# Experts of a two-layer kernel: the weights' split placed in the stage before, and gated ranks turned four tiles at a time

## The chip, the cores and the metric

The kernel runs on one core of one Trainium2 chip. The metric is the time of one execution on the device, in microseconds, as the median of several runs. The engines are TensorE (PE in the profile, its weight loads PEld), VectorE (DVE), ScalarE (ACT), GpSimd (POOL) and SyncE (SP), which here issues the transfers. They run side by side and wait for one another through semaphores.

## The reference

Four blocks follow one another on an input of 4 x 256 tokens with 512 features, each as `x = x + layernorm(block(layernorm(x)))`: a selective scan (Mamba), a base projection with gated low-rank experts, a second state-space mixer with 128 heads, and a quantized feed-forward block. The change touches the end of the first block and the second:

```python
base = jnp.einsum('bsd,od->bso', x, W_base) + b_base
gate = jax.nn.softmax(xf @ W_gate.T, axis=-1)
thr = jax.nn.sigmoid(xf @ W_thr + b_thr[0]) * MAX_THRESHOLD
adapted = gate - thr[:, None]
selected = (adapted >= 0).astype(x.dtype)
w = adapted * selected
w = w / wsum                      # wsum: the sum of w, 1 where it is 0
h = jnp.einsum('nd,erd->ner', xf, A_w)        # 8 experts of rank 16
moe = jnp.einsum('ner,ne,eor->no', h, w, B_w) * SCALING
return base + moe.reshape(base.shape)
```

Eight experts of rank 16 make 128 ranks, so one token's gated ranks fill one column of 128 once they are turned (transposed).

## The kernel before

Tokens are 1024, in 8 tiles of 128 (`MT = 8`), the 512 features 4 pieces of 128 (`KD = 4`). Every matrix product in full precision is made of three (`mm3`, line 76): both operands are split into a high part, rounded to the type that TensorE takes fast, and a low part, the rest; the products high x high, high x low and low x high are added in a bank of PSUM. To split a weight costs one copy, `wh = round(ws)`, and one subtraction, `wl = ws - wh`.

The kernel is a row of blocks, one for each stage; a block ends when all engines have finished it. Inside a block each engine has its own list of instructions, written out by hand, and takes them strictly in order. Two blocks matter.

**The projection stage**, `out_proj_and_norm` (line 672). SyncE loads the weights in four pieces into two buffers `op_ws`, the eight tiles of x and, for the next stage, the experts' weights `ex_ws` (lines 722 to 731). ScalarE rounds (`weights_high`), GpSimd subtracts (`weights_low`). TensorE makes tiles 0 to 3 together and then tiles 4 to 7 one by one, turning normalized tiles between (lines 796 to 806). For each tile m the loops of the other engines do, in this order: VectorE the statistics of the product, those of x of the tile before, the shift (line 886) and the normalized tile before (line 892); ScalarE the roots, the normalization (line 827) and the high part of a turned tile (line 832); GpSimd the addition to x (line 747). GpSimd waits once for all of x, ahead of its `low(5)` (line 742).

**The experts' stage**, `experts_and_norm` (line 924). It begins with the split of the experts' weights, 4 pieces of 128x650: ScalarE makes the four high parts (line 1100), VectorE two low parts (line 1125) and GpSimd two (line 1001). TensorE waits for all of them and then makes, for 8 tiles, the ranks and gates (`rank`), and the base of 4 tiles (`base`), in four banks `ex_pa`. Meanwhile VectorE makes the gates of all tiles and multiplies the ranks by them (`gates`, `ex_hg`). Then comes the loop over tiles. TensorE:

```python
for m in range(MT):
    if m + 1 < MT:
        turn_hw(m + 1)     # line 1037: turn the gated ranks of tile m+1
    up(m)                  # line 1041: add the experts' part of tile m to its base
    if m + 4 < MT:
        base(m + 4)        # in the bank that tile m left
    if m >= 3:
        turn(m - 3)        # line 1048: turn the normalized tile
```

`up(m)` takes the turned ranks from `ex_hT`, to which ScalarE copies them from the bank `ex_pk` (line 1076). ScalarE's order for one m is: this copy, two roots, `norm_o` (1085), a root, `scaled` (1092), `x_high` (1096). VectorE's is: `biased` (1162, takes `ex_pa` out of its bank and adds the bias), the statistics (1157), those of x of the tile before, `invert_o`, `normed` (1182), `second`, `x_low` (1191). GpSimd's is `add_x(m)` (993) and `weighted(m - 1)` (997). Behind the loop stands `mixer_steps`, the next block.

## Time and profile before

| | us |
|---|---|
| median of 3 runs | 2636.84 (2635.39 to 2639.63) |
| the profiled execution | 2640.62 |
| its span in the profile | 2638.8 |
| TensorE, VectorE, ScalarE, GpSimd busy in the span | 2313.2, 1935.8, 1479.5, 1270.1 |
| projection stage | from 618.4 |
| experts' stage | from 693.5 |
| the block behind it | from 783.1 |

The span is one execution seen by the hardware profiler. A row of the timeline gives the start in the span, the length, the engine, the line of the program, and what is written from what; the brackets at its end tell how long the engine had stood idle and which instruction released it. An instruction's start and the end of the one before on its engine may overlap by a tenth of a microsecond. A line such as 78 to 80 is that of the helper `mm3`, so matmuls are told apart by the tiles that they write.

### The profile page before, as it was taken

Reading aid. Unit: us, or ns where it says so; the run is one execution under the profiler, and the core shown is the slowest. Engines: PE = TensorE matmul, PEld = TensorE weight load, DVE = VectorE, ACT = ScalarE, POOL = GpSimd, SP = SyncE. Lnnn points to the kernel's source line nnn. Section 1 sums busy time; section 2 is a strip of 40 time slices with the busy share of each in tenths; the row PEclk is TensorE's granted clock in tenths of the full one; section 3 lists DMA queues with packets and bytes.
Section 4 is the critical chain, followed back from the end, with each engine's and each line's share of the span. In section 5 each row is a group of like instructions: output and inputs, shape, how many; then the busy total and the mean of one; then the engine's idle time right before and its main releaser. Section 6 shows DMA issues by size and latency. Waiting matters only on the chain. (4 is left out here: it accounts for less than half of the span.)

```text
span 2638.8 us, 34072 instructions
## 1 busy us (share of the span) xinstructions
PE 2313.2 (88%) x11172; PEld 1668.5 (63%) x11172; DVE 1935.8 (73%) x3129; ACT 1479.5 (56%) x3119; POOL 1270.1 (48%) x806
## 2 busy tenths in 40 slices
PE   5967676667756999999999999999999999779997
PEld 4532222224535677777777777777777777569996
DVE  4559998996454895685776775866866957688777
ACT  2344444444333885785866866966956857642221
POOL 1119888895232572463553643643634624442212
PEclk9988998998877999999999999999999999799999
DMA  2021030002003331322322322312312313301010
GB/s 81 26 81 49 0 111 16 0 0 84 17 32 100 102 109 57 95 92 64 103 69 72 112 72 67 118 57 79 121 52 81 107 57 95 102 25 49 25 49 33
DMA packets 112756, 175.47 MB, mean 66 GB/s; under 512 B 9617, under 2 KB 77585, under 8 KB 111569
## 3 DMA queue, kind: packets, MB, share of 16 engines
q1 hardware_dynamic: 112592, 173.42, 20.6%
q8 instruction: 87, 1.43, 0.2%
q14 instruction: 77, 0.62, 0.1%
HBM read 166.97 MB, written 6.42 MB: 66 GB/s over the span
## 5 line engine op out<-in xcount | busy, mean ns | idle before, releaser
L78 PE MATMUL mg_pb<-xTh,mg_wh 128*128 128x512 f32 x1152 | 479.8, 416 | 16.9 <-POOL mg_wl L1475 16.9
L1485 POOL TENSOR_TENSOR mg_y<-mg_hT,mg_sg 128x512 f32<-128x512 f32 x128 | 187.9, 1468 | 598.9 <-DVE mg_hT L1721 598.9
L79 PE MATMUL mg_pb<-xTl,mg_wh 128*128 128x512 f32 x1152 | 454.3, 394 | 0.0
L80 PE MATMUL mg_pb<-xTh,mg_wl 128*128 128x512 f32 x1152 | 452.8, 393 | 0.0
L667 PE MATMUL ss_y<-ss_pr,cst 128*128 128x512 f32 x512 | 279.7, 680 | 124.6 <-POOL ss_pr L649 124.5
L1669 DVE SCALAR_TENSOR_TENSOR mg_hT<-mg_pb,mg_cw,mg_hT 128x510 f32<-128x510 f32 (+2 forms) x432 | 318.7, 742 | 31.3 <-ACT mg_hT L1841 22.6
L649 POOL TENSOR_TENSOR ss_pr<-o,ss_bc 128x1024 f32<-128x1024 f32 x128 | 301.7, 2373 | 46.8 <-DVE o L618 25.5
L1696 DVE TENSOR_TENSOR mg_m<-mg_gb,mg_cb 128x384 f32<-128x384 f32 x512 | 265.7, 550 | 72.2 <-ACT mg_gb L1891 67.9
L667 PEld LDWEIGHTS ss_y<-ss_pr,cst 128*128 128x128 f32 x512 | 99.3, 211 | 305.4 <-POOL ss_pr L649 224.0
L549 ACT ACTIVATE ss_da<-dt,ss_na 128x510 f32 (+1 forms) x256 | 165.9, 680 | 207.9 <-DVE o L618 207.9
L78 PEld LDWEIGHTS mg_pb<-xTh,mg_wh 128*128 128x128 f32 x1152 | 217.5, 189 | 76.1 <-issue 19.2
L80 PEld LDWEIGHTS mg_pb<-xTh,mg_wl 128*128 128x128 f32 x1152 | 217.6, 189 | 51.3
L79 PEld LDWEIGHTS mg_pb<-xTl,mg_wh 128*128 128x128 f32 x1152 | 218.2, 189 | 38.6
L1891 ACT ACTIVATE mg_gb<-mg_nd 128x256 f32<-128x256 f32 x512 | 189.8, 371 | 54.6 <-DVE mg_nd L1714 54.5
L618 DVE TENSOR_TENSOR_SCAN o<-ss_da,ss_dbx 128x1024 f32<-128x1024 f32 x96 | 215.6, 2274 | 0.0
L1885 ACT ACTIVATE mg_gb<-mg_abc,mg_tabs 128x128 f32<-128x128 f32 x512 | 183.1, 358 | 23.4 <-DVE mg_m L1696 22.4
L1475 POOL TENSOR_TENSOR mg_wl<-mg_ws,mg_wh 128x1024 fp32r<-128x1024 f32 x72 | 177.5, 2466 | 6.0
L78 PE MATMUL mg_tb<-mg_wogh,mg_yh 128*128 128x512 f32 x448 | 180.0, 402 | 0.0
L79 PE MATMUL mg_tb<-mg_wogl,mg_yh 128*128 128x512 f32 x448 | 177.1, 395 | 0.0
L80 PE MATMUL mg_tb<-mg_wogh,mg_yl 128*128 128x512 f32 x448 | 177.0, 395 | 0.0
L1571 PE MATMUL mg_py<-mg_m,mg_hc 128*64 128x256 f32 x1024 | 166.5, 404 | 8.5 <-DVE mg_m L1696 8.3
L1745 DVE SCALAR_TENSOR_TENSOR o<-mg_tb,mg_rs,o 128x512 f32<-128x512 f32 x56 | 41.8, 747 | 179.5 <-PE mg_tb L80 179.5
(312 smaller groups left out, 5243.9 us busy)
## 6 DMA issues: line engine op xcount, KB each, us to landing
mg_abc<-acs_rows SPq DMA_DIRECT2D x256, 256.0 KB, 3.5
mg_ws<-in_w_in SPq DMA_DIRECT2D x72, 512.0 KB, 4.0
ss_bc<-bc_rows SPq DMA_DIRECT2D x16, 1024.0 KB, 6.4
mg_wos<-in_w_out SPq DMA_DIRECT2D x64, 256.0 KB, 3.7
ff_ws<-in_w SPq DMA_DIRECT2D x7, 1024.0 KB, 4.7
x<-in_x SPq DMA_DIRECT2D x16, 256.0 KB, 5.2
ip_ws<-in_w_in SPq DMA_DIRECT2D x8, 512.0 KB, 3.6
ff_w2s<-in_w SPq DMA_DIRECT2D x7, 512.0 KB, 5.9
```

The costliest lines, as they stand in the source:

```text
L78: pe.matmul(out, lhs[0], rhs[0], start=start, stop=False)
L79: pe.matmul(out, lhs[0], rhs[1], start=False, stop=False)
L80: return pe.matmul(out, lhs[1], rhs[0], start=False, stop=stop)
L618: dve.tensor_tensor_scan(hh[n % RH], da[n % DA][:], src[:].rearrange("p a t -> p (a t)"), 0.0, ALU.mult, ALU.add).then_inc(s_h, 1)
L649: pool.tensor_tensor(pr[n % 2][:], two(hh[n % RH]), row(NST + n), ALU.mult).then_inc(s_pr, 1)
L667: i = pe.matmul(yb[:, a * HALF:(a + 1) * HALF], ident, pr[n % 2][:, a, :], start=False, stop=n == NST - 1)
L1475: pool.tensor_tensor(wl[s % 2][:], ws[:], wh[s % 2][:].bitcast(F32), ALU.subtract).then_inc(s_lo, 1)
L1485: pool.tensor_tensor(yb[:, p % RING, t], hT[s % 2][:, t], sg[s % 2][:, t], ALU.mult).then_inc(s_y2, 1)
L1669: i = dve.scalar_tensor_tensor(out=d3, in0=s3, scalar=w[:, TAPS - 1 - k:TAPS - k], in1=d3, op0=ALU.mult, op1=ALU.add)
L1696: dve.tensor_tensor(mm[u % 4][:], gb[u % 2][:, 0:BLK], cbt[:, u // 2, :], ALU.mult).then_inc(s_m, 1)
L1885: act.activation(gb[u % 2][:, 2 * P:BLK], abc[(BATCH * p + b) % 3][:, hh, P:SEQ], ACT.Exp, bias=tabs[g % 2][:, 2, 2 * b, 2 * q + hh:2 * q ...
L1891: act.activation(gb[u % 2][:, 0:2 * P], nd[u % 4][:], ACT.Exp, scale=1.0 if by_dve(p, b) else -1.0).then_inc(s_e, 1)
```

## The change

Four things are done.

1. The split of the experts' weights is placed in the projection stage. In the iterations m = 2 to 5 of the tile loops ScalarE makes one high part at the end of its iteration, and GpSimd one low part behind its addition to x. The tensors `ex_wh` and `ex_wl` are therefore allocated before that stage and handed on. The experts' stage begins without a split, and TensorE without a wait for one.
2. To have room for them, the two weight buffers `op_ws` of the projection stage lie inside x (tiles 0 to 3), and its small statistics inside `sz`. SyncE loads x's tiles 4 to 7 early, then the remaining weights and `ex_ws`, and tiles 0 to 3 only when all low parts are made. The small tensors of the step weights (`st_w`) are allocated outside the scope of x.
3. The gated ranks of four tiles are turned into one bank `ex_pk` (128x512), twice, ahead of the loop, and ScalarE copies each bank with one instruction, also ahead of its loop.
4. `up(m)` waits for the copy of its four tiles and takes a quarter of it.

```diff
-        ws = [sb(c, f"op_ws{i}", [P, 2, DM]) for i in range(2)]
+        ex_ws, ex_wh, ex_wl = ex_w
+        ws = [x[:, 2 * i:2 * i + 2, :] for i in range(2)]
...
+        small = sz[:, 0, 0:21 * MT].rearrange("p (n m) -> p n m", m=MT)
...
                     if j == 1:
-                        for m in range(MT):
+                        for m in range(HT, MT):
                             sp.dma_start(x[:, m, :], x_tok[:, m, :]).then_inc(s_x, 16)
-                        sp.dma_start(ex_ws[:], I["w_ex"]).then_inc(s_x, 16)
+                sp.dma_start(ex_ws[:], I["w_ex"]).then_inc(s_x, 16)
+                sp.wait_ge(s_wl, HT)
+                for m in range(HT):
+                    sp.dma_start(x[:, m, :], x_tok[:, m, :]).then_inc(s_x, 16)
...
                     if m < 2:
                         low(6 + m)
+                    elif m < 2 + KD:
+                        k = m - 2
+                        pool.wait_ge(s_exh, k + 1)
+                        pool.tensor_tensor(ex_wl[:, k, :], ex_ws[:, k, :], ex_wh[:, k, :].bitcast(F32), ALU.subtract
+                                           ).then_inc(s_exl, 1)
+                pool.wait_ge(s_exl, KD)
...
+                def expert_weights_high(k):
+                    if k == 0:
+                        act.wait_ge(s_wl, HT)
+                        act.wait_ge(s_x, 16 * (MT + 1))
+                    act.activation(ex_wh[:, k, :], ex_ws[:, k, :], ACT.Copy).then_inc(s_exh, 1)
...
                     if m >= 2:
                         x_high(m - 2)
+                    if 2 <= m < 2 + KD:
+                        expert_weights_high(m - 2)
...
-        hT = [sb(c, f"ex_hT{i}", [P, P]) for i in range(2)]
+        hT = [sb(c, f"ex_hT{i}", [P, 4 * P]) for i in range(2)]
...
-                for i, k in enumerate((2, 3)):
-                    pool.wait_ge(s_wh, k + 1)
-                    pool.tensor_tensor(wl[:, k, :], ex_ws[:, k, :], wh[:, k, :].bitcast(F32), ALU.subtract
-                                       ).then_inc(s_wlp, 1)
...
-                def turn_hw(m):
-                    pe.wait_ge(s_hw, m + 1)
-                    if m >= 2:
-                        pe.wait_ge(s_hT, m - 1)
-                    pe.transpose(pk[m % 2][:, 0:P], hg[:, m, 0:NE * ER], ident).then_inc(s_ht, 1)
+                def turn_hw(i):
+                    pe.wait_ge(s_hw, 4 * i + 4)
+                    for m in range(4):
+                        last = pe.transpose(pk[i][:, m * P:(m + 1) * P], hg[:, 4 * i + m, 0:NE * ER], ident)
+                    last.then_inc(s_ht, 1)
 
                 def up(m):
-                    pe.wait_ge(s_hT, m + 1)
-                    pe.matmul(pa[m % 4][:], hT[m % 2][:], bw[:], start=False, stop=True).then_inc(s_base, 1)
+                    pe.wait_ge(s_hT, m // 4 + 1)
+                    r = slice(m % 4 * P, (m % 4 + 1) * P)
+                    pe.matmul(pa[m % 4][:], hT[m // 4][:, r], bw[:], start=False, stop=True).then_inc(s_base, 1)
...
-                pe.wait_ge(s_wlv, 2)
-                pe.wait_ge(s_wlp, 2)
...
                 turn_hw(0)
+                turn_hw(1)
                 for m in range(MT):
-                    if m + 1 < MT:
-                        turn_hw(m + 1)
                     up(m)
...
-                def copied(m):
-                    act.wait_ge(s_ht, m + 1)
-                    if m >= 2:
-                        act.wait_ge(s_base, m - 1)
-                    act.activation(hT[m % 2][:], pk[m % 2][:, 0:P], ACT.Copy).then_inc(s_hT, 1)
+                def copied(i):
+                    act.wait_ge(s_ht, i + 1)
+                    act.activation(hT[i][:], pk[i][:], ACT.Copy).then_inc(s_hT, 1)
...
-                for k in range(KD):
-                    act.activation(wh[:, k, :], ex_ws[:, k, :], ACT.Copy).then_inc(s_wh, 1)
...
+                copied(0)
+                copied(1)
                 for m in range(MT + 3):
                     if m < MT:
-                        copied(m)
                         root(0, mv[0][:, m, 1:2], m)
...
-                for k in range(2):
-                    dve.wait_ge(s_wh, k + 1)
-                    dve.tensor_tensor(wl[:, k, :], ex_ws[:, k, :], wh[:, k, :].bitcast(F32), ALU.subtract
-                                      ).then_inc(s_wlv, 1)
```

Three places show how instructions move. The first is GpSimd's list in the second half of the projection stage (`x` is the addition to x, `op_yl` the low part of an activation), before:

```order
L742 TENSOR_TENSOR op_yl<-xc,op_yh 128x1024
L747 TENSOR_TENSOR x<-x,o 128x512 x6
L718 UNCONDITIONAL_BRANCH
L983 UNCONDITIONAL_BRANCH
L1001 TENSOR_TENSOR ex_wl<-ex_ws,ex_wh 128x650 x2
```

and now:

```order
L750 TENSOR_TENSOR op_yl<-xc,op_yh 128x1024
L755 TENSOR_TENSOR x<-x,o 128x512
L769 TENSOR_TENSOR ex_wl<-ex_ws,ex_wh 128x650
L755 TENSOR_TENSOR x<-x,o 128x512
L769 TENSOR_TENSOR ex_wl<-ex_ws,ex_wh 128x650
L755 TENSOR_TENSOR x<-x,o 128x512
L769 TENSOR_TENSOR ex_wl<-ex_ws,ex_wh 128x650
L755 TENSOR_TENSOR x<-x,o 128x512
L769 TENSOR_TENSOR ex_wl<-ex_ws,ex_wh 128x650
L755 TENSOR_TENSOR x<-x,o 128x512 x2
L723 UNCONDITIONAL_BRANCH
```

The branches are the border of the blocks: four subtractions stand before it, between additions to x, where two stood behind it.

The second is ScalarE's list in the experts' loop, from the copy of tile 2's turned ranks on (`ex_sd` are the roots, `o` the normalization, `ex_h` the scaled tile, `xTh` the high part of the turned tile), before:

```order
L1076 ACTIVATE ex_hT<-ex_pk 128x128
L1080 ACTIVATE ex_sd<-ex_mv,eps 128x1 x2
L1085 ACTIVATE o<-o,ex_shift,ex_inv 128x512
L1080 ACTIVATE ex_sd<-ex_ms,eps 128x1
L1092 ACTIVATE ex_h<-o,ex_inv 128x512
L1076 ACTIVATE ex_hT<-ex_pk 128x128
```

and now, from the beginning of the loop on:

```order
L1088 ACTIVATE ex_hT<-ex_pk 128x512 x2
L1092 ACT_TABLE_LOAD
L1092 ACTIVATE ex_sd<-ex_mv,eps 128x1
L1097 ACTIVATE o<-o,ex_shift,ex_inv 128x512
L1092 ACTIVATE ex_sd<-ex_mv,eps 128x1 x2
L1097 ACTIVATE o<-o,ex_shift,ex_inv 128x512
L1092 ACTIVATE ex_sd<-ex_ms,eps 128x1
```

The copy stands once in every iteration before, behind all of ScalarE's work on the tile ahead, and now twice in all, in front of the loop. The third is TensorE's list from the end of the first four bases on, before:

```order
L80 MATMUL ex_pa<-ex_wh,xTl 128x512
L1037 MATMUL ex_pk<-cst,ex_hg 128x128 x2
L1041 MATMUL ex_pa<-ex_bw,ex_hT 128x512
L78 MATMUL ex_pa<-ex_wh,xTh 128x512
L79 MATMUL ex_pa<-ex_wl,xTh 128x512
```

and now:

```order
L80 MATMUL ex_pa<-ex_wh,xTl 128x512
L1052 MATMUL ex_pk<-cst,ex_hg 128x128 x8
L1058 MATMUL ex_pa<-ex_bw,ex_hT 128x512
L78 MATMUL ex_pa<-ex_wh,xTh 128x512
L79 MATMUL ex_pa<-ex_wl,xTh 128x512
```

All eight turns now stand ahead of the first experts' part (`ex_bw`), and none inside the loop.

## Rows read from the trace of the kernel before

**Rows 1.** The windows view: busy time and granted clock of stretches

```profile
core 0: us, PE busy (x) PEld busy (x) DVE busy (x) ACT busy (x) POOL busy (x), PEclk, DMA share, GB/s
693.00:699.00 6.00, 0.09 (x1) 0.12 (x1) 1.75 (x3) 2.65 (x4) 3.20 (x2) 0.50 0.55 174
699.00:724.00 25.00, 24.74 (x147) 22.34 (x148) 6.70 (x29) 3.72 (x6) 2.94 (x8) 0.94 0.00 1
810.00:1000.00 190.00, 172.82 (x902) 130.61 (x903) 142.48 (x242) 137.01 (x307) 100.42 (x70) 0.94 0.33 101
```

**Rows 2.** The waits view of 693 to 783 us: us in total, times, longest

```profile
PEld ex_pa L1041 <- ACT ex_hT L1076: 16.5, 7, 4.7
```

**Rows 3.** Timeline, head of the experts stage: start, length, instruction, idle before

```profile
693.47 2.65 ACT L1100 ACTIVATE ex_wh<-ex_ws 128x650 fp32r<-128x650 f32 x4 [1.03 <-PEq L718]
...
698.91 0.55 PE L78 MATMUL ex_pk<-ex_wh,xTh 128*128 128x256 f32 x1 [7.09 <-POOL ex_wl L1001]
```

**Rows 4.** Timeline, TensorE and ScalarE, first line 1041, later turn and copy

```profile
723.08 0.38 PE L1037 MATMUL ex_pk<-cst,ex_hg 128*128 128x128 f32 x2
723.72 1.13 PE L1041 MATMUL ex_pa<-ex_bw,ex_hT 128*128 128x512 f32 x2 [0.26 <-ACT ex_hT L1076]
...
744.17 0.60 PE L1048 MATMUL ex_tb<-cst,ex_h 128*128 128x128 f32 x4
...
744.81 0.60 ACT L1096 ACTIVATE xTh<-ex_tb 128x512 fp32r<-128x512 f32 x1
```

**Rows 5.** Timeline, VectorE and TensorE, tiles 5 and 6 of the loop

```profile
753.91 0.69 DVE L1162 TENSOR_TENSOR o<-ex_pa,ex_bb 128x512 f32<-128x512 f32 x1 [1.60 <-PE ex_pa L1041]
...
758.75 0.69 DVE L1191 TENSOR_TENSOR xTl<-ex_tb,xTh 128x512 fp32r<-128x512 f32 x1 [0.93 <-ACT xTh L1096]
...
758.93 2.07 PE L1041 MATMUL ex_pa<-ex_bw,ex_hT 128*128 128x512 f32 x2 [3.98 <-ACT ex_hT L1076]
...
761.04 0.69 DVE L1162 TENSOR_TENSOR o<-ex_pa,ex_bb 128x512 f32<-128x512 f32 x1 [1.60 <-PE ex_pa L1041]
```

**Rows 6.** Timeline, VectorE, tiles 0 and 1 of the loop

```profile
724.96 0.69 DVE L1162 TENSOR_TENSOR o<-ex_pa,ex_bb 128x512 f32<-128x512 f32 x1 [4.56 <-PE ex_pa L1041]
...
729.77 0.69 DVE L1162 TENSOR_TENSOR o<-ex_pa,ex_bb 128x512 f32<-128x512 f32 x1 [2.45 <-PE ex_pa L1041]
```

**Rows 7.** Timeline, VectorE and GpSimd, tile 4 of the loop, and tile 7's beginning

```profile
746.79 0.69 DVE L1162 TENSOR_TENSOR o<-ex_pa,ex_bb 128x512 f32<-128x512 f32 x1 [0.66 <-PE ex_pa L1041]
...
748.34 0.66 DVE L1157 BATCH_NORM_STATS2 ex_st<-x 128x6 f32<-128x512 f32 x1
...
752.41 1.27 POOL L993 TENSOR_TENSOR x<-x,o 128x512 f32<-128x512 f32 x1
...
768.16 0.69 DVE L1162 TENSOR_TENSOR o<-ex_pa,ex_bb 128x512 f32<-128x512 f32 x1 [1.60 <-PE ex_pa L1041]
```

**Rows 8.** Timeline, the projection stage on four engines

```profile
638.56 3.03 POOL L736 TENSOR_TENSOR op_wl<-op_ws,op_wh 128x1024 fp32r<-128x1024 f32 x1 [1.45 <-ACT op_wh L814]
...
652.34 2.39 POOL L742 TENSOR_TENSOR op_yl<-xc,op_yh 128x1024 fp32r<-128x1024 f32 x1 [3.34 <-ACT op_yh L819]
...
667.63 0.29 ACT L823 ACTIVATE op_sd<-op_mv,eps 128x1 f32<-128x1 f32 x1 [1.58 <-DVE op_mv L873]
...
670.29 0.16 DVE L886 SCALAR_TENSOR_TENSOR op_shift<-op_mv,op_inv 128x1 f32<-128x1 f32 x1
...
671.35 1.29 POOL L747 TENSOR_TENSOR x<-x,o 128x512 f32<-128x512 f32 x1 [2.08 <-ACT o L827]
...
675.25 1.11 PE L791 MATMUL op_tb<-cst,o 128*128 128x128 f32 x4 [2.43 <-DVE o L892]
```

**Rows 9.** The view of tile ex_ws, GpSimd's subtraction: ns min/median/max

```profile
L1001 POOL TENSOR_TENSOR ex_wl<-ex_ws,ex_wh x2: 1551/1618/1685, 695.6 to 697.2; 128x650 fp32r<-128x650 f32 x2
```

**Rows 10.** Timeline, VectorE, a subtraction beside GpSimd's and one alone

```profile
624.55 2.54 DVE L868 TENSOR_TENSOR op_yl<-xc,op_yh 128x1024 fp32r<-128x1024 f32 x1 [1.36 <-ACT op_yh L819]
...
641.43 1.25 DVE L868 TENSOR_TENSOR op_yl<-xc,op_yh 128x1024 fp32r<-128x1024 f32 x1 [2.10 <-ACT op_yh L819]
```

**Rows 11.** The page's DMA issues: count, KB each, us to landing

```profile
x<-in_x SPq DMA_DIRECT2D x16, 256.0 KB, 5.2
```

More of the change, by code:

```diff
@@ L137, in build @@
             with scope() as c_xt:
-                with scope() as c_x:
+                with scope() as c_st, scope() as c_x:
                     with scope() as c1:
@@ L152, in build @@
                         ex_ws = sb(c_x, "ex_ws", [P, KD, DM + NE * ER + GW], side="right")
-                        out_proj_and_norm(nc, sem, clear_stages, spare, sb, banks, I, xc, sz, o, x, xT, ex_ws, cst, eps,
+                        ex_w = (ex_ws, sb(c_x, "ex_wh", [P, KD, DM + NE * ER + GW], F32R, side="right"),
+                                sb(c_x, "ex_wl", [P, KD, DM + NE * ER + GW], F32R, side="right"))
+                        out_proj_and_norm(nc, sem, clear_stages, spare, sb, banks, I, xc, sz, o, x, xT, ex_w, cst, eps,
                                           x_tok)
@@ L682, in out_proj_and_norm @@
         yl = [sb(c, f"op_yl{i}", [P, 2 * HALF], F32R) for i in range(2)]
-        st = [sb(c, f"op_st{i}", [P, MT, 6]) for i in range(2)]
-        mv = [sb(c, f"op_mv{i}", [P, MT, 2]) for i in range(2)]
-        sd = [sb(c, f"op_sd{i}", [P, MT]) for i in range(2)]
-        inv = [sb(c, f"op_inv{i}", [P, MT]) for i in range(2)]
-        shift = sb(c, "op_shift", [P, MT])
+        small = sz[:, 0, 0:21 * MT].rearrange("p (n m) -> p n m", m=MT)
+        st = [small[:, 6 * i:6 * i + 6, :].rearrange("p s m -> p (s m)").rearrange("p (m s) -> p m s", s=6) for i in range(2)]
+        mv = [small[:, 12 + 2 * i:14 + 2 * i, :].rearrange("p s m -> p (s m)").rearrange("p (m s) -> p m s", s=2)
+              for i in range(2)]
+        sd, inv = [small[:, 16 + i, :] for i in range(2)], [small[:, 18 + i, :] for i in range(2)]
+        shift = small[:, 20, :]
         ob = banks(c, "op_b", 6)
@@ L696, in out_proj_and_norm @@
         s_t, s_xhi, s_xlo = sem("op_turned"), sem("op_x_hi"), sem("op_x_lo")
+        s_exh, s_exl = sem("op_ex_w_hi"), sem("op_ex_w_lo")
         def bank(m):
@@ L929, in experts_and_norm @@
     with ExitStack() as c:
-        wh = sb(c, "ex_wh", [P, KD, DM + N2], F32R)
-        wl = sb(c, "ex_wl", [P, KD, DM + N2], F32R)
+        _, wh, wl = ex_w
         st_ws, st_wh, st_wl = st_w
```

25 lines of the change are left out of this document (12 added, 13 removed).

## The prediction

> **What bounds the kernel now.** I read the busy time by stage first, then the waits of the experts stage, then its timeline engine by engine. The kernel runs stage after stage, each in a block of its own that ends when every engine has finished; so what a stage loses is lost for the whole kernel, and two stages are touched here: the projection (618 to 693 us) and the experts (693 to 783 us). The first six microseconds of the experts stage hold one matmul, at a granted clock of 0.50 [rows 1]. In the waits of that stage TensorE's weight load waits 16.5 us, in 7 waits, for ScalarE's copy of `hT` [rows 2]. Two places, then: the head of the stage and the loop over eight tiles.
>
> The head: ScalarE begins the stage at 693.47 by rounding the experts' weights (four copies, 2.65 us), then VectorE and GpSimd subtract, and TensorE's first matmul stands at 698.91, released by GpSimd's subtraction [rows 3]. The loop: TensorE cannot add the experts' part of tile m+1 (line 1041) before ScalarE has copied its turned ranks, and that copy stands in ScalarE's queue behind all the normalization of tile m, which waits for VectorE, which waits for TensorE. The last iterations show the ring whole: VectorE takes tile 5 from its bank at 753.91, lowers an earlier tile at 758.75, TensorE starts line 1041 at 758.93 after waiting 3.98 us for the copy, needs 2.07 us for it, and VectorE takes tile 6 at 761.04, a period of 7.13 us [rows 5].
>
> **The change, part by part.**
>
> *The split moved out of the head.* TensorE's first rank matmul then has nothing in front of it but the block's start. ScalarE's first instruction runs at 693.47, so I put TensorE at 693.5 instead of 698.91: 698.91 - 693.5 = **5.4 us gained** [rows 3]. The first matmuls run at 1.2 GHz in both cases: the clock is at 0.50 in the wait [rows 1], and the engine has also little to do before the stage's end, so the slow matmuls move along and cost nothing new. (If they were full speed, see the rivals.) VectorE's two subtractions go too; nothing waited for them alone.
>
> *The split put into the projection stage.* ScalarE gets four copies of some 0.7 us (2.65 / 4 [rows 3]), each behind the turned tile's copy in an iteration; it is idle 1.58 us there, behind that copy (667.63) [rows 8], so they are hidden. GpSimd gets four subtractions of 128x650; one took 1.55 to 1.69 us [rows 9]. Its queue has 2.08 us of idle time before the next addition to x (671.35) [rows 8]: hidden on GpSimd itself, with 0.4 us left. If that cover were gone, an addition would come late and each iteration would be longer by the excess.
>
> What they could disturb is VectorE. A 128x1024 subtraction on VectorE took 2.54 us while GpSimd worked on SBUF beside it and 1.25 us alone [rows 10]. The first new GpSimd subtraction follows the addition of tile 2, which ends where the idle time before 671.35 begins, 671.35 - 2.08 = 669.27; so it lies from there to about 670.85, and VectorE's one-column product of two SBUF operands (`op_shift`, 670.29) lies inside it [rows 8]. No row shows such a small operation beside GpSimd; it is between not delayed (0) and held until GpSimd ends (0.55). Only the first iteration matters: from then on all of VectorE's work is later by the same amount, and the next three subtractions end before the products. And it is on the path: the turn of tile 3 at 675.25 waits for VectorE's `o`, and the last projection tile follows that turn on TensorE [rows 8]. I take **0.5 us lost**, since the 2.54 us row is the nearest.
>
> The Trainium skill has this as a rule: SBUF — State Buffer, section "SBUF: two separate sides", says that a VectorE operation with two SBUF inputs and a GpSimd operation share a port pair as an exclusive lock, and the loser waits for the whole instruction. The trace agrees for the large subtraction, and by the rule the small product waits too, so the term is 0.5; without it the term is 0 and the forecast half a microsecond lower.
>
> *The transfers.* Staging inside x puts only four x tiles ahead of the third weight transfer, so it can only land earlier. The other four x tiles now wait for the last `op_wl`, which ends at 638.56 + 3.03 = 641.6 [rows 8]. Four issues of half a microsecond and the 5.2 us that an x transfer takes to land [rows 11] end near 649. GpSimd wants all of x before its `op_yl` at 652.34 [rows 8]: 3 us of slack. The small statistics inside sz are written after sz's last reader of that part and change no instruction. Cost **0**.
>
> *Four turned tiles in a bank.* Eight transposes and two copies replace eight and eight. Before, the first line 1041 starts 0.64 us after the first transpose (723.72 - 723.08) [rows 4]. Now the copy waits for four transposes (0.60 us, by the row of line 1048) and takes the 0.60 us of a 128x512 copy (line 1096), with less than 0.1 us of handing over: 1.25. So **0.6 us lost**, once. The second copy and the table load for the square root must be done before the first root is wanted; VectorE takes tile 0 only at 724.96 [rows 6], 1.24 us behind that start, and has the statistics to make first, so I count nothing for them.
>
> *The loop without the ring.* Now TensorE waits for its bank alone, and the loop's period is the longest of three others.
> - TensorE's own: take the period of tile 0, 729.77 - 724.96 = 4.81, less the single transpose that stood before line 1041 [rows 6] (two of them took 0.38 us [rows 4], and their steps overlap, so I take 0.1): 4.7 us. It holds for tiles 0 to 2, in which TensorE still has four matmul tiles to make up.
> - VectorE with ScalarE: VectorE's queue ends tile m with `xTl`, released by ScalarE's `xTh`, 758.75 - 753.91 = 4.84 us after it began, and 0.69 us long [rows 5]. The next tile can begin at 5.5 us. This stands in both kernels, since it doesn't pass through the copy.
> - GpSimd: in tile 4, begun at 746.79, the addition to x starts at 752.41 and ends 6.89 us after the beginning; the statistics of x that wait for it are taken 1.55 us into the next tile (748.34 - 746.79) [rows 7]. So the period can't be under 6.95 - 1.55 = 5.4 us once `xTl` is in the loop.
>
> The time from the beginning of tile 0 to that of tile 7 was 768.16 - 724.96 = 43.2 us [rows 6, 7]. Now: tiles 0 to 2 in two periods of 4.7 = 9.4; from tile 2 to 4, the addition to x holds the statistics until 6.95 us after tile 2 began, and the tile after that one begins 5.5 - 1.55 = 3.95 us behind them, 10.9; then three periods of 5.5 = 16.5. Together 36.8: **6.4 us gained**. TensorE's slow clock in the late tiles (2.07 us for line 1041) is then off the path. The bounds are 5.5 us (VectorE's operations, now beside GpSimd's, delayed by 0.1 to 0.2 a tile) and 7.0 us (periods of 5.4 and 4.6). The tail behind tile 7 has the same order, so it moves as a whole.
>
> **Sum:** -5.4 + 0.5 + 0.6 - 6.4 = -10.7 us. The profiled execution took 2640.62 us, with a span of 2638.8, and lies 3.8 us above the median of the runs; it would be 2629.9, and the median 2636.84 - 10.7 = **2626.1 us**. What this kernel's runs can tell from no change is about 0.2%, or 5.3 us (the three runs spread over 4.2 us).
>
> **The rivals.**
> - *The loop keeps its period.* If what bounds a tile late in the loop is the chain of VectorE, ScalarE and GpSimd, at 7.1 us, and the copy only happens to end with it, only the head is gained: -5.4 + 0.5 + 0.6 = -4.3, 2632.5 us, within the 0.2%. For it: those engines' rows fill the period densely. Against it: VectorE idles 1.60 us for line 1041 in the late tiles [rows 5], and that line's row names the copy. 8%.
> - *TensorE starts the stage at 2.4 GHz.* It would have stood still for under 2 us, where it now stands 7.1 us [rows 3]. From 699 to 724 us, in which TensorE is busy throughout, the granted clock is 0.94 [rows 1]: 0.06 x 25 = 1.5 us of full speed are missing, and would be saved: 2624.6. Against it: behind the last projection tile TensorE's list has only turns in that stage. 12%.
> - *GpSimd's new work costs all four times.* Each subtraction holding VectorE for its whole 1.6 us gives 6.4 instead of 0.5: -10.7 + 5.9 = -4.8, 2632 us; half of that, 2629. For it, rows 10; against it, the places of the products as worked out above. 6%.
> - *Slower: TensorE spends more of the mixer at half clock.* The mixer starts 11 us earlier against whatever sets the clock. From 810 to 1000 us the granted clock is 0.94 on average [rows 1], so some 0.12 of 190 us, 23 us, go at half of it, and each such microsecond costs 0.5. To end 5.3 us above the median, 16 us must be lost, so 32 us more at half clock than now. Against it: every instruction from the block boundary on has the same order and the same waits before it. 2%.
> - *The change does the moving but a part of it is undone elsewhere* (x late for `op_yl`): 3 us of slack before it costs anything, and each microsecond behind it costs one. It would have to be 14 us late to cancel the gain. 2%.
>
> **How the numbers follow.** The forecast has 70%, with its own range from 2624 to 2628.5 (the bounds of the loop, 0 to 0.55 for the port, a microsecond for the scatter of a median). The full-speed start takes the range down to 2622, the cheaper half of the GpSimd rival takes it up to 2630.5, and I leave the head-only case outside. Faster by over 0.2% (under 2631.6): the forecast 0.70, the full-speed start 0.12, the cheap half of the GpSimd case 0.03, and 0.03 of the cases that lie at the edge (head only, x late), 0.88. Within 0.2%: the rest of head only, of GpSimd and of x late, 0.09. Slower: the half-clock case and a very late x, 0.03.
>
> **What would show it.** TensorE's first `ex_pk` matmul within 0.2 us of the stage's start, and no subtraction of `ex_wl` in the stage; two `ex_hT` copies of about 0.6 us; only the first line 1041 matmul waiting for ScalarE; VectorE's additions (`o` from `ex_pa`) 4.7 us apart at first, about 6.2 once, and 5.5 at the end; the projection stage as long as before to within 0.6 us; a span of the two stages shorter by 10 to 11 us and everything behind unchanged. I am wrong if the late periods stay near 7 us, if the projection stage grows by more than a microsecond, or if TensorE waits at the head for something hidden now by the split.

## The result and the profile after

The changed kernel takes 2626.94 us (median of 6 runs, 2625.1 to 2627.43); the kernel before, run beside it, 2638.24 us (6 runs, 2635.09 to 2640.43). The ratio is 0.9957, with a 95% interval of 0.9944 to 0.9970: 11.3 us faster, and by the interval between 7.9 and 14.8 us. The forecast was 2626.1 us. The profiled execution took 2627.43 us with a span of 2625.6.

The two stages, from the profiles (a stage begins with the first SyncE DMA issue in it; "to tile 0" is the time from there to VectorE's first addition `o` from `ex_pa`, the loop runs from that to the eighth):

| | projection | to tile 0 | loop | tail | experts in all |
|---|---|---|---|---|---|
| before | 75.02 | 31.50 | 43.20 | 14.94 | 89.64 |
| after | 76.46 | 26.92 | 36.59 | 14.92 | 78.43 |
| difference | +1.4 | -4.6 | -6.6 | 0 | -11.2 |

The spans differ by 13.2 us. Of that, 2.5 us lie ahead of the projection stage, in work that the change does not touch (this point lies between 612.8 and 618.4 us in the profiles of this study), and 0.9 behind the experts. What is the change's own is -11.2 + 1.4 = -9.8 us.

First the head. The timeline on TensorE, its weight load and SyncE at the start of the experts stage, in the columns of [rows 3]:

```profile
692.37 0.33 SPq L992 DMA_DIRECT2D ex_bt<-in_b_thr  x1
692.37 0.29 PEld L78 LDWEIGHTS ex_pk<-ex_wh,xTh 128*128 128x128 f32 x1 [2.05 <-issue]
692.40 0.55 PE L78 MATMUL ex_pk<-ex_wh,xTh 128*128 128x256 f32 x1 [1.68 <-PEq L723]
```

The first matmul no longer waits for a subtraction; it stands 0.03 us behind the stage's start, and had idled 1.68 us before it in place of 7.09 [rows 3]. In the kernel before, the same distance was 5.45 us.

Next the hand-over to line 1058 (line 1041 before), from the same view:

```profile
716.78 1.03 PE L1052 MATMUL ex_pk<-cst,ex_hg 128*128 128x128 f32 x8
717.41 1.09 ACT L1088 ACTIVATE ex_hT<-ex_pk 128x512 f32<-128x512 f32 x2 [7.63 <-PE ex_pk L1052]
...
718.06 1.13 PE L1058 MATMUL ex_pa<-ex_bw,ex_hT 128*128 128x512 f32 x2 [0.25 <-ACT ex_hT L1088]
```

From the first transpose to the first of the matmuls that need the copy it takes 1.28 us, against 0.64 before [rows 4]. The first tile pays this and no other does: the waits of 692 to 772 us (in total, times, longest) have for that line, under seven waits and 16.5 us before [rows 2],

```profile
PEld ex_pa L1058 <- ACT ex_hT L1088: 0.5, 1, 0.5
```

The loop itself, in the timeline of VectorE (its two operations at a tile's ends) and of GpSimd:

```profile
719.29 0.69 DVE L1168 TENSOR_TENSOR o<-ex_pa,ex_bb 128x512 f32<-128x512 f32 x1 [5.30 <-PE ex_pa L1058]
...
733.39 0.69 DVE L1168 TENSOR_TENSOR o<-ex_pa,ex_bb 128x512 f32<-128x512 f32 x1 [0.78 <-PE ex_pa L1058]
...
735.67 0.69 DVE L1163 BATCH_NORM_STATS2 ex_st<-x 128x6 f32<-128x512 f32 x1 [0.64 <-POOL x L1013]
...
739.59 0.68 DVE L1168 TENSOR_TENSOR o<-ex_pa,ex_bb 128x512 f32<-128x512 f32 x1
...
749.40 1.26 POOL L1017 TENSOR_TENSOR ex_h<-ex_h,ex_nw 128x512 f32<-128x512 f32 x1 [2.94 <-ACT ex_h L1104]
...
749.84 0.69 DVE L1197 TENSOR_TENSOR xTl<-ex_tb,xTh 128x512 fp32r<-128x512 f32 x1 [0.93 <-ACT xTh L1108]
...
750.45 0.68 DVE L1168 TENSOR_TENSOR o<-ex_pa,ex_bb 128x512 f32<-128x512 f32 x1
...
750.63 1.27 POOL L1013 TENSOR_TENSOR x<-x,o 128x512 f32<-128x512 f32 x1
...
751.99 0.66 DVE L1163 BATCH_NORM_STATS2 ex_st<-x 128x6 f32<-128x512 f32 x1
...
755.88 0.68 DVE L1168 TENSOR_TENSOR o<-ex_pa,ex_bb 128x512 f32<-128x512 f32 x1
```

The additions are 4.71, 4.71, 4.68, 6.20, 5.43, 5.43 and 5.43 us apart, against 4.81 for the first period [rows 6] and 7.13 for a late one [rows 5]. The single long one, from 733.39 to 739.59, holds the wait for GpSimd's addition to x (735.67) and the first `xTl` in the loop. In the last periods VectorE's addition follows `xTl` with no wait for TensorE, where it used to idle 1.60 us for it [rows 5]. GpSimd is nearly as late: its addition to x ends at 751.90, and the statistics that need it start at 751.99.

Last the projection stage, on GpSimd and VectorE:

```profile
665.08 1.29 POOL L755 TENSOR_TENSOR x<-x,o 128x512 f32<-128x512 f32 x1
...
666.33 1.62 POOL L769 TENSOR_TENSOR ex_wl<-ex_ws,ex_wh 128x650 fp32r<-128x650 f32 x1
...
667.41 0.56 DVE L908 SCALAR_TENSOR_TENSOR sz<-sz 128x1 f32<-128x1 f32 x1
...
670.10 1.57 POOL L769 TENSOR_TENSOR ex_wl<-ex_ws,ex_wh 128x650 fp32r<-128x650 f32 x1
...
671.70 0.16 DVE L908 SCALAR_TENSOR_TENSOR sz<-sz 128x1 f32<-128x1 f32 x1
```

The one-column product (`op_shift`, now a part of `sz`) starts inside GpSimd's first new subtraction and takes 0.56 us, in place of 0.16 [rows 8]; it ends at 667.97, with GpSimd's 667.95. The second subtraction ends at 671.67, just ahead of the product at 671.70, and the two later products take 0.16 us too.

### The profile page after: what moved, and what is told of

It is laid out like the page before. It is cut to its first block and busy times, and to the rows that moved or that the text cites. A ratio compares the mean times of both kernels' runs of the same rounds, so it can differ in the third digit from the quotient of the medians.

```text
span 2625.6 us, 34057 instructions
## 1 busy us (share of the span) xinstructions
PE 2314.9 (88%) x11172; PEld 1670.2 (64%) x11172; DVE 1933.6 (74%) x3127; ACT 1479.3 (56%) x3113; POOL 1273.0 (48%) x808
```

## The experiments

Each is the changed kernel with the edit shown, except where the kernel before is named. Times are medians, with the ratio to the kernel before that ran beside it and its 95% interval; stage lengths are from one profile each. Kernels ran beside each other in three groups (`e1`, `e2`, `e3`, `e5`; `e4`, `e6`, `e7`, `e9`; `after_again`, `e8`, `e10`, `e11`); between groups, and with the changed kernel's first runs, the ratios are to be compared and not the microseconds.

**One half of the change at a time.** `e1_split` has the moved split but the old transposes and copies; `e2_bank` is the kernel before with the bank of four alone.

```diff
# e1_split, TensorE and ScalarE (e2_bank: the kernel before with - and + the other way round)
-                turn_hw(1)
                 for m in range(MT):
+                    if m + 1 < MT:
+                        turn_hw(m + 1)
                     up(m)
...
-                copied(0)
-                copied(1)
                 for m in range(MT + 3):
                     if m < MT:
+                        copied(m)
                         root(0, mv[0][:, m, 1:2], m)
```

In `turn_hw`, `up` and `copied` the tiles and semaphore counts go with it.

> Only the first half of the change: the weights' split stands in the projection stage and the staging inside x, while the ranks are turned and copied tile by tile as before. My theory (two separate gains): TensorE's first rank matmul within 0.1 us of the stage's start, the experts' stage 5.4 us shorter than the 89.6 us of before (84.2), the loop from VectorE's first to its last taking from the bank still 43.2 us with late periods of 7.1 us, and the whole some 5 us faster (ratio 0.998). Rival (the head's gain is taken back, because the loop or the gates wait for something else that starts at the same time): stage 87 us or more, ratio 1.000. Rival (the head also shortens the loop, since TensorE comes warm into it): stage 82 us or less.

> Only the second half of the change: four gated tiles turned into a bank and copied together ahead of the loop; the weights' split stays at the head of the experts' stage and the projection stage is untouched. My theory: the loop takes 36.6 us in place of 43.2, with periods of 4.7, then once about 6.2, then 5.4; the first line with the experts' part starts 1.25 us behind the first turn in place of 0.64; stage 83.8 us in place of 89.6; the whole 5.8 us faster (ratio 0.998). Rival (the copy was not what bound the loop, the chain of VectorE, ScalarE and GpSimd was): late periods stay at 7.1 us, stage 90 us, ratio 1.000. The projection stage keeps its 75.0 us but for the clock of the last tile.

`e1_split` took 2632.34 us (12 runs, ratio 0.9981, 0.9973 to 0.9990). Its periods are those of before, 4.81 to 7.13 us, its loop 43.24 us, and the ring stands in its waits as in [rows 2]:

```profile
PEld ex_pa L1057 <- ACT ex_hT L1090: 16.5, 7, 4.7
```

To tile 0 it needs 27.03 us, 4.5 less than before, and its experts' stage is 85.2 us long where 84.2 were expected: 24 of its rank matmuls are slow in place of 15, at 0.09 us each (see the clock below). `e2_bank` took 2630.84 us (11 runs, 0.9975, 0.9966 to 0.9984): 32.11 us to tile 0 (0.6 more than before), a loop of 36.55 and a stage of 83.6 us. The stages are 4.45 and 6.06 us shorter than before, 10.5 together; with both halves it is 11.2 in the first profile (16 slow matmuls) and 10.4 in the second, `after_again` (25). The ratios 0.9981 and 0.9975 multiply to 0.9956; both halves together measured 0.9957, but the intervals alone would leave room for some 3 us. So the two gains are separate to within 1 us of the stage, and the rival by which the loop keeps its period is out.

**What sets the new period.** Two orders were loosened: on VectorE (`e5_xlow`, `xTl` of a tile one iteration later, behind the addition from TensorE's bank), on GpSimd (`e6_pool`, the product with the norm's weight one iteration later), and both (`e3_both`).

```diff
# e5_xlow, VectorE
-                for m in range(MT + 3):
+                for m in range(MT + 4):
                     if m < MT:
                         biased(m)
+                    if m >= 4:
+                        x_low(m - 4)
...
-                    if m >= 3:
-                        x_low(m - 3)
# e6_pool, GpSimd
                     add_x(m)
-                    if m >= 1:
-                        weighted(m - 1)
+                    if m >= 2:
+                        weighted(m - 2)
+                weighted(MT - 2)
                 weighted(MT - 1)
```

> The changed kernel with two orders changed in the experts' loop: GpSimd adds x of tile m before it weights tile m-2 (weighting one tile later than now in its queue), and VectorE lowers the turned tile of the iteration before behind taking the next tile from its bank, not ahead of it. My theory (two bounds side by side set the 5.43 us: VectorE waiting for ScalarE's high part, and the statistics of x waiting for GpSimd's addition): with both gone the late periods fall to 4.6 to 4.8 us, VectorE's own work; from tile 2 to 4 it takes 9.4 us in place of 10.9; the stage falls from 78.4 us to 73 to 75; the whole 3 to 5 us faster than the changed kernel (ratio to before 0.994). Rival (TensorE's turns at the slow clock are next): periods stay above 5.2 us, at most 1 us gained.

> The changed kernel with only VectorE's order changed (it lowers the turned tile one iteration later, behind taking the next tile from its bank), GpSimd's order kept. My theory (two bounds within 0.03 us of each other): the late periods stay at 5.4 us, now held by VectorE's statistics of x waiting for GpSimd's addition; stage 78.4 us within 0.5; time that of the changed kernel within 1 us. Rival (only the wait for ScalarE's high part bounds the loop): late periods 4.7 us, stage 76 us, 2 to 3 us faster than the changed kernel.

> The changed kernel with only GpSimd's order changed (it adds x of tile m before it weights tile m-2). Theory (two bounds side by side): the step that takes 6.2 us falls to 5.5, since no addition to x holds VectorE there, and the late periods stay at 5.43 us, now held by VectorE's wait for ScalarE's high part alone; loop 35.9 us in place of 36.6; the tail behind tile 7 some 1 us shorter, as the last addition to x comes earlier; stage 77 us. Rival (GpSimd's addition is the only bound of the late periods): late periods 4.7 us and a loop of 33.5.

| | periods from tile 3 on | loop | tail | experts in all | median, ratio |
|---|---|---|---|---|---|
| changed kernel | 6.20 5.43 5.43 5.43 | 36.59 | 14.92 | 78.43 | 2626.94, 0.9957 |
| `e5_xlow` | 5.16 4.83 5.40 5.41 | 34.80 | 16.49 | 78.92 | 2627.76 (6), 0.9965 |
| `e6_pool` | 5.51 5.43 5.43 5.43 | 35.90 | 13.43 | 76.27 | 2625.88 (4), 0.9957 |
| `e3_both` | 5.16 4.41 5.18 4.42 | 33.20 | 14.01 | 74.95 | 2620.28 (6), 0.9940 |

With VectorE's order loosened two periods get shorter (5.16 and 4.83), but the last two fall from 5.43 to 5.40 and no further, and VectorE now waits for GpSimd in them; timeline of `e5_xlow`:

```profile
744.92 0.67 DVE L1168 TENSOR_TENSOR o<-ex_pa,ex_bb 128x512 f32<-128x512 f32 x1
...
746.46 0.66 DVE L1197 TENSOR_TENSOR xTl<-ex_tb,xTh 128x512 fp32r<-128x512 f32 x1
...
748.03 0.69 DVE L1163 BATCH_NORM_STATS2 ex_st<-x 128x6 f32<-128x512 f32 x1 [0.91 <-POOL x L1013]
```

With GpSimd's alone it stays at 5.43, held by `xTl` (0.93 us of waiting for ScalarE's `xTh`, as before the edit). With both it falls to 4.4 to 5.2, where 4.6 to 4.8 were expected, and from tile 2 to 4 it takes 9.8 us in place of the 9.4 expected. So the loop has two bounds within 0.03 us of each other, as the prediction had them at 5.5 and 5.4. In the long periods that are left (5.16 and 5.18) VectorE idles for TensorE, which is the next bound; timeline of `e3_both`:

```profile
740.40 0.69 DVE L1169 TENSOR_TENSOR o<-ex_pa,ex_bb 128x512 f32<-128x512 f32 x1 [1.25 <-PE ex_pa L1059]
...
749.99 0.69 DVE L1169 TENSOR_TENSOR o<-ex_pa,ex_bb 128x512 f32<-128x512 f32 x1 [0.70 <-PE ex_pa L1059]
```

What `e5_xlow` gains in the loop it gives back in the tail (16.49 in place of 14.92). VectorE only runs ahead of GpSimd there: GpSimd's addition to x of tile 7 starts 41.99 us behind VectorE's tile 0, against 42.19 in the changed kernel, and the tail waits for it.

In the medians `e5_xlow` and `e6_pool` can't be told from the changed kernel, and the interval of `e3_both` (0.9928 to 0.9951) still touches that of the changed kernel (0.9944 to 0.9970); that it is faster rests on its stage, 3.5 us shorter.

**The port of VectorE and GpSimd.** `e4_double` makes every new GpSimd subtraction twice; `e7_place` moves the split one iteration later, behind the products.

```diff
# e4_double, GpSimd (with a wait for the first of the two before the second)
+                        for _ in range(2):
                             pool.tensor_tensor(ex_wl[:, k, :], ex_ws[:, k, :], ex_wh[:, k, :].bitcast(F32), ...
# e7_place, GpSimd; on ScalarE the same shift
-                    elif m < 2 + KD:
-                        k = m - 2
+                    elif 3 <= m < 3 + KD:
+                        k = m - 3
```

> The changed kernel with each of GpSimd's four subtractions in the projection stage made twice, one behind the other (the result is the same). Theory (GpSimd's work there is hidden but for the port): two subtractions and the addition to x take 4.5 us of a period of 3.9, so the addition of the next tile comes 0.7 us late each time, and VectorE's small product and its subtraction of the mean are held behind GpSimd; the turn of tile 3 comes 1.5 to 2 us later than in the changed kernel, the later iterations have TensorE's last tile as cover, and the projection stage grows from about 75.2 us (with five slow matmuls in the last tile) to 76.7 to 77.3. Rival (no lock on small operations, GpSimd's queue alone counts): VectorE's product lasts 0.16 us everywhere, and the stage grows by 0.7 us or less. The experts' stage stays as in the changed kernel.

> The changed kernel with the split of the experts' weights one iteration later (3 to 6 in place of 2 to 5) on ScalarE and GpSimd. Theory (an exclusive port): in the changed kernel the first of GpSimd's subtractions held VectorE's one-column product for 0.40 us (0.56 us in place of 0.16). In iterations 3 to 6 each subtraction ends just before the product, so no product lasts over 0.2 us, and from TensorE's first matmul to the turn of tile 3 it takes 48.0 us as in the kernel before, not 48.4. Rival (the 0.40 us came from elsewhere, as from the statistics lying in sz): still 48.4.

In `e4_double` all four products meet a subtraction (0.56, 0.36, 0.41 and 0.45 us), and so does VectorE's subtraction of the mean, which takes 1.8 us in place of 0.55; GpSimd's first pair, and line 916 of that kernel on VectorE:

```profile
658.60 0.55 DVE L916 TENSOR_SCALAR o<-x,sz 128x512 f32<-128x512 f32 x1
...
663.70 3.32 POOL L770 TENSOR_TENSOR ex_wl<-ex_ws,ex_wh 128x650 fp32r<-128x650 f32 x2
...
665.44 1.85 DVE L916 TENSOR_SCALAR o<-x,sz 128x512 f32<-128x512 f32 x1
...
670.07 1.78 DVE L916 TENSOR_SCALAR o<-x,sz 128x512 f32<-128x512 f32 x1
...
674.67 1.83 DVE L916 TENSOR_SCALAR o<-x,sz 128x512 f32<-128x512 f32 x1
```

The turn of tile 3 comes 50.25 us after the stage's first matmul, against 48.41 in the changed kernel: 1.84 us more, so the rival in which GpSimd's queue alone counts (0.7 us or less) is out. The projection stage is 77.62 us long, 0.3 over the range expected; 8 matmuls of its last tile are slow where 5 were assumed. The kernel takes 2629.61 us (9 runs, 0.9974, 0.9964 to 0.9984); that interval overlaps the changed kernel's, so the cost is shown by the stage and not by the whole.

In `e7_place` the first subtraction comes one iteration later and ends as the product begins, and no product takes over 0.16 us:

```profile
668.42 1.59 POOL L769 TENSOR_TENSOR ex_wl<-ex_ws,ex_wh 128x650 fp32r<-128x650 f32 x1
...
670.00 0.16 DVE L908 SCALAR_TENSOR_TENSOR sz<-sz 128x1 f32<-128x1 f32 x1
```

The statistics still lie in `sz` there, so the rival that blames their place is out. The time from the start of the product of iteration 2 to that of iteration 4, in us:

| before | `e7_place` | changed kernel | `e6_pool` (same order here) | `e4_double` |
|---|---|---|---|---|
| 10.52 | 10.52 | 10.94 | 10.95 | 11.47 |

So the hold costs 0.42 us and goes when the subtraction is moved. But `e7_place` gains nothing that the median shows: 2626.72 us (5 runs, 0.9959, 0.9946 to 0.9973). And its turn of tile 3 stands at 48.37 us behind the first matmul, where 48.0 were expected (48.02 before). That 0.35 us lies ahead of the first split: of the stage's first 96 matmuls 9 run at the slow spacing of 0.43 us in place of 0.23, against 7 before, and the 96th starts 23.54 us behind the first in place of 23.18. So it is TensorE's clock at the stage's beginning, and the time from product to product is the better measure of the hold.

**TensorE's clock at the head.** The first 8 us of the experts stage in three profiles (windows view; columns as in [rows 1]): the changed kernel, its second run `after_again`, and `e9_warm`, in which TensorE makes 16 matmuls behind the turns of tiles 5, 6 and 7 of the projection stage, into a bank that nobody reads.

```diff
# e9_warm, TensorE, end of the projection stage
                 for m in range(4, MT):
                     turn(m)
+                    for _ in range({4: 0, 5: 6, 6: 6, 7: 4}[m]):
+                        pe.matmul(ob[2][:], wh[:, 0, 0:P], wh[:, 1, :], start=True, stop=True)
```

> The changed kernel with 16 extra matmuls of 512 columns into a bank that nobody reads, 6, 6 and 4 of them behind the turns of tiles 5, 6 and 7 at the end of the projection stage. Theory (the slow matmuls at the stage's head are what its early start has not cured): TensorE's clock rises before or soon after the first rank matmul, fewer than 10 of the rank products run at the slow spacing of 0.21 us where the kernels with the early head had 16 to 24, and the time from the stage's start to VectorE's first tile falls from 26.9 us (27.6 in the others) to 25.5 to 26; the turns are at full speed too; 1 to 2 us faster than the changed kernel. Rival (the extra matmuls stand in front of the turns and of the block's end): the projection stage grows by as much as the head gains.

> The changed kernel itself, beside the three others on the same chip, for its ratio and one more profile. Theory: ratio 0.996, experts' stage 78.4 us with 16 slow rank products or 79.2 with 24, loop 36.6 us again with the same periods to 0.05 us, projection stage 75.2 to 76.6 depending on how many of the last tile's matmuls run at the slow spacing (5 or 12).

```profile
692.37:700.37 8.00, 7.97 (x54) 8.00 (x55) 1.21 (x4) 0.00 (x0) 1.72 (x5) 0.78 0.43 131
```

```profile
693.67:701.67 8.00, 7.97 (x46) 8.00 (x47) 0.91 (x3) 0.00 (x0) 1.73 (x5) 0.66 0.41 131
```

```profile
694.66:702.66 8.00, 7.97 (x66) 8.00 (x67) 1.51 (x5) 0.00 (x0) 1.14 (x4) 1.00 0.41 131
```

The granted clock is 0.78, 0.66 and 1.00: a part of the first two stretches ran at 1.2 GHz, and none of the third. The same 8 us hold 54, 46 and 66 matmuls. Counted by their spacing (0.21 us in place of 0.12), 16, 25 and 1 of them are slow, and VectorE's tile 0 begins 26.92, 27.75 and 25.39 us into the stage. Before, after 7.1 us of standing still, 15 were slow. Of the other kernels with the early head, `e6_pool` has 16, `e10_bestwarm` 7, and the rest 23 to 28. Each slow matmul costs 0.09 us: up to 1.2 us lost (28 - 15) against "the slow matmuls move along", and 1.5 to 2.4 us to gain at full speed. The projection stage of `e9_warm` is 76.33 us long, no longer than the changed kernel's 76.46, so the rival in which it pays for the extra matmuls is out. In the medians the gain of `e9_warm` can't be seen: 2626.06 us (5 runs, 0.9952, 0.9938 to 0.9966) beside the changed kernel's 0.9957; the second run of that gave 2625.74 us (5 runs, 0.9955, 0.9941 to 0.9968). Between two executions of one kernel the number of slow matmuls differs, 16 against 25. The Trainium skill (TensorE: Matmul & The Clock Gate, section "What's actually happening") says of a kernel's start that the same kernel can show a different number of slow matmuls from run to run; the two profiles here show it in the middle of a kernel.

**The slack of x.** `e11_xlate` holds the last four x transfers back until GpSimd has made its `low(4)`.

```diff
# e11_xlate, SyncE
                 sp.wait_ge(s_wl, HT)
+                sp.wait_ge(s_lop, 1)
                 for m in range(HT):
                     sp.dma_start(x[:, m, :], x_tok[:, m, :]).then_inc(s_x, 16)
```

> The changed kernel with x's tiles 0 to 3 loaded only when GpSimd's first op_yl is made, 8 us later than now. Theory (the late x is hidden as long as it is there before GpSimd's second op_yl, and TensorE has 1.3 us more of slack before tile 5): x lands 2 us behind the time at which that op_yl starts now (25.1 us behind TensorE's first matmul), so it starts at 27.3, and TensorE waits 0.9 us ahead of tile 5; the projection stage is 0.9 us longer, with all else alike. Rival (x lands in time even then, or more slack): TensorE does not wait between tiles 4 and 5.

In the changed kernel they are issued from 638.09 to 640.24, the last has landed at 644.3, and `op_yl` wants them at 649.45: 5 us of slack. Held back, they set the start of `op_yl`; timeline of `e11_xlate`:

```profile
648.11 1.75 SPq L737 DMA_DIRECT2D x<-in_x  x4
...
653.80 2.37 POOL L751 TENSOR_TENSOR op_yl<-xc,op_yh 128x1024 fp32r<-128x1024 f32 x1 [5.76 <-DMA x<-in_x]
...
656.22 0.50 PE L78 MATMUL op_b<-op_wh,op_yh 128*128 128x512 f32 x1 [0.93 <-POOL op_yl L751]
...
657.44 0.70 DVE L895 BATCH_NORM_STATS2 sz<-x 128x6 f32<-128x512 f32 x1 [6.00 <-POOL x L756]
```

TensorE loses 0.93 us there, as expected. But the projection stage is 78.14 us long, 2.35 more than in `after_again` beside it, where 0.9 were expected. What sets it is not TensorE's wait but VectorE's: the addition to x stands behind `op_yl` in GpSimd's queue, and the statistics that need it wait 6.00 us, against 3.61 in `after_again`:

```profile
655.64 0.69 DVE L894 BATCH_NORM_STATS2 sz<-x 128x6 f32<-128x512 f32 x1 [3.61 <-POOL x L755]
```

That is 2.39 us more, and from the first product to the second it takes 9.11 us in place of 6.72, 2.39 more too; the turns that follow are that much later. The kernel takes 2631.36 us (10 runs, 0.9977, 0.9967 to 0.9986), 5.6 more than the 2625.74 of `after_again`; some 3 us of that are not in the stage's length and stay open.

**The best version.** `e8_best` is `e3_both` with `e7_place`, `e10_bestwarm` that with the 16 matmuls of `e9_warm`.

```diff
# e8_best and e10_bestwarm: VectorE's order in the experts' loop (as in e5_xlow)
+                    if m >= 4:
+                        x_low(m - 4)
...
# GpSimd's order there (as in e6_pool)
+                    if m >= 2:
+                        weighted(m - 2)
...
# GpSimd, projection stage; on ScalarE the same shift (as in e7_place)
+                    elif 3 <= m < 3 + KD:
+                        k = m - 3
...
# e10_bestwarm alone, TensorE, end of the projection stage (as in e9_warm)
+                    for _ in range({4: 0, 5: 6, 6: 6, 7: 4}[m]):
+                        pe.matmul(ob[2][:], wh[:, 0, 0:P], wh[:, 1, :], start=True, stop=True)
```

> The changed kernel with both new orders in the experts' loop (GpSimd's addition ahead of the weighting of tile m-2, VectorE's lowering of a turned tile one iteration later) and the split of the weights in the iterations 3 to 6. Theory: the gains add, since they lie behind one another: 3.5 to 4.5 us from the loop and its tail, 0.4 us from the product that is held no more; stage 74 to 75 us, 4 to 5 us faster than the changed kernel on this chip. Rival (the placing is lost in the scatter of the clock): only the loop's part is to be seen.

> The same with the 16 extra matmuls at the end of the projection stage. Theory: the full-speed start adds its 1.5 to 2.3 us, since the head lies before the loop: from the stage's start to VectorE's first tile 25.4 us, stage 72.5 to 73.5 us, 6 to 7 us faster than the changed kernel, ratio 0.993. Rival (the extra matmuls cost the projection stage the same): no difference to the kernel without them.

`e8_best` took 2623.83 us (5 runs, 0.9947, 0.9934 to 0.9961), its experts stage 75.00 us. The stage is 4.2 us shorter than in `after_again` beside it, but the median only 1.9 us lower, where 4 to 5 were expected. `e10_bestwarm` took **2618.76 us** (5 runs, 2617.66 to 2623.29; 0.9935, 0.9922 to 0.9949), with 73.27 us: 26.07 to tile 0 (25.4 were expected; 7 matmuls are slow) and a loop of 33.17. It beats both kernels, the changed one by 7.0 us in the same comparison, in which each of its runs is faster than each of `after_again` (from 2623.81 us); the intervals of the two ratios touch (0.9949 and 0.9941). The intervals of `e3_both`, `e8_best` and `e10_bestwarm` overlap, so what the matmuls at the end add is likely but not shown by the medians alone.

## Why the prediction was right, step by step

| term | forecast | measured |
|---|---|---|
| split out of the head | -5.4 | -5.4 (5.45 to 0.03) |
| four tiles in a bank | +0.6 | +0.64 (0.64 to 1.28) |
| loop | -6.4 | -6.6 (43.20 to 36.59) |
| product held by GpSimd | +0.5 | +0.4 in the product, +0.42 over two iterations |
| transfers | 0 | 0 (5 us of slack, not 3) |
| slow matmuls at the head | 0 | +0.2 in this profile, up to +1.2 in others |
| rest of the projection stage | 0 | +1.0 in this profile |

- *The head* went as said, and TensorE's wait is gone whole. The step "the slow matmuls move along and cost nothing new" was nearly right in this profile (16 slow in place of 15) and wrong in most others: with the early head, eight of ten profiles that make no extra matmuls have 23 to 28 slow ones. The rival in which they are at 2.4 GHz did not happen by itself; made to happen, it was worth the 1.5 us that was named for it (26.92 to 25.39).
- *The loop.* All three bounds were there in the sizes given: 4.7 us for TensorE, 5.43 for `xTl` (forecast 5.5), 5.40 for GpSimd (forecast 5.4). The step between, 10.9 us from tile 2 to 4, measured 4.68 + 6.20 = 10.88. The 36.8 us were 36.6 since three periods were 0.07 us shorter each.
- *The port.* The 0.5 was right in kind and near in size (0.4), and only the first subtraction met a product, as the argument on places had it. The rule of the Trainium skill that was weighed (SBUF — State Buffer, section "SBUF: two separate sides") holds here for an operation of one column as well: the product ended 0.02 us behind GpSimd's. `e4_double` shows what the rival with the cost in all four iterations looks like, with twice the subtractions. The argument on places held narrowly: the second subtraction ended 0.03 us ahead of its product (671.67 and 671.70).
- *The projection stage* grew by 1.4 us where 0.5 was forecast, over the bound of "more than a microsecond" that I had named as a sign of being wrong. The sum had no term for the rest, 1.0 us. The stage's first matmul came 0.3 us sooner (8.45 us behind the stage's start, 8.79 before), and the last tile took 1.4 us more: between the turns of tiles 3 and 4 the profile after has 8.75 us, that before 7.37, and 12 of its matmuls run at half speed in place of 5. Windows of 661 to 693 us, before and then after:

```profile
661.00:693.00 32.00, 19.40 (x84) 15.26 (x82) 21.08 (x58) 12.95 (x27) 11.64 (x9) 0.82 0.00 1
```

```profile
661.00:693.00 32.00, 20.70 (x79) 16.51 (x80) 20.48 (x54) 15.25 (x31) 16.27 (x11) 0.72 0.00 1
```

The granted clock is 0.72 in place of 0.82 (0.73 if the second stretch begins at 660.54 and ends with the stage, at 692.37). The second profile of the same kernel (`after_again`) has 0.83 there, 6 slow matmuls, and a stage of 75.79 us: 0.8 us over before, of which 0.4 is the port. So the excess is the clock's, and it differs between executions of one kernel. Whether the change makes it likelier is open: of the seven profiles in which a single subtraction holds the product and x is not late, three have 12 slow matmuls in the last tile and four 4 to 6; the five without the hold all have 5 or 6.
- *The mixer.* From 810 to 1000 us the granted clock is 0.98 after and 0.94 before [rows 1], but that compares different pieces of the program. The block behind the experts begins 12.3 us later before (783.1 and 770.8 us); from 822.3 to 1012.3 us the clock before is 0.97, and both stretches hold 183.45 us of TensorE's work. The rival of more time at 1.2 GHz in the mixer has nothing for it.
- *The sum.* -5.4 + 0.6 + 0.5 - 6.4 = -10.7 was forecast, and -9.8 measured between the stages of the two profiles (-9.7 with `after_again`), just short of the 10 to 11 that were named as a sign of being right; between the medians it is -11.3. So the mechanism and each large term are shown, but that the median came within 0.8 us of the forecast is in part luck: the interval of the measured gain is 7 us wide, and the start of the projection stage alone moves by 5.6 us between profiles. That the median of before was 2638.24 in the comparison and 2636.84 in the runs shown first makes the last difference larger; in the microseconds of the changed kernel alone the forecast was 0.8 us low.

## What to carry to other kernels

A copy that sits in one engine's in-order queue behind work that depends on the copy's own consumer makes a ring; taking it out of the loop shortens the period only down to the next bound. So work out every other engine's period from one tile's rows beforehand. Here two of them stood 0.03 us apart: loosening either alone gained nothing in the last tiles, and both together took the last three periods from 5.43 to 4.67 us on average. Work hidden in another engine's idle time still has to be placed against what VectorE does beside GpSimd: look which VectorE operations start inside it. Here SCALAR_TENSOR_TENSOR with SBUF operands and TENSOR_SCALAR on x were held; the statistics (0.69 us at 666.41) and RECIPROCAL (0.14 us at 667.24), begun inside the subtraction of 666.33 to 667.95, were not. When a wait in front of TensorE is removed, count the slow matmuls behind it in several executions, since a shorter idle did not make them fewer here.

## What was not expected of the hardware

- After 1.7 us of standing still, with little work in the microseconds before it, TensorE ran 16 to 28 matmuls at 1.2 GHz; after 7.1 us it was 15. Sixteen matmuls without a use, made before, left one in `e9_warm` and seven in `e10_bestwarm`.
- A product of one column (128x1, SBUF operands) took 0.56 us in place of 0.16 beside GpSimd's subtraction, and a 128x512 subtraction with two per-partition operands 1.78 to 1.85 us in place of 0.55. A TENSOR_TENSOR with one of its two inputs in PSUM was not held: `xTl` of the projection stage took 0.69 us at 669.31, begun inside GpSimd's addition to x (668.86 to 670.14), and `xTl` of the experts' stage 0.69 at 769.83 with GpSimd idle.
- The projection stage starts between 612.8 and 618.4 us in profiles of kernels that are equal up to there, half of the gain that was to be measured.
